# Attention in a gated block: the outputs of a group in bursts of three and five key blocks instead of four and four

### What does this kernel compute?

```python
attn = jnp.einsum('bhqd,bhkd->bhqk', q, k)
attn = attn + position_bias
attn = attn / SCALE
attn = jax.nn.softmax(attn, axis=-1)
y = jnp.einsum('bhqk,bhkd->bhqd', attn, v)
y = y.transpose(0, 2, 1, 3).reshape(B, Tq, C)
return y @ W_proj
```

### What does the change do?

A constant splits the key blocks of a group's outputs: the first burst of `outputs` takes three key blocks and the second takes the other five. Nothing else is moved: the places of the two bursts among the turns and scores, the banks and all waits stay.

```diff
+        FIRST_KEYS = NKT // 2 - 1
...
                     turn(h, h3, t - 13, 0)
-                    outputs(h, g - 3, range(0, NKT // 2))
+                    outputs(h, g - 3, range(0, FIRST_KEYS))
                     turn(h, h3, t - 13, 1)
                     turn(h, h3, t - 12, 0)
                     turn(h, h3, t - 12, 1)
...
                     if h == H and g == 1:
 
-                        outputs(h, g - 3, range(NKT // 2, NKT))
+                        outputs(h, g - 3, range(FIRST_KEYS, NKT))
                         turn(h, h3, t - 10, 0)
                     else:
                         turn(h, h3, t - 10, 0)
-                        outputs(h, g - 3, range(NKT // 2, NKT))
+                        outputs(h, g - 3, range(FIRST_KEYS, NKT))
```

### Where does the old version spend its time?

One profiled execution on the slowest core, in us unless ns is written; L12 is line 12 of the kernel. 1 busy time (PEld: TensorE's weight loads), 2 busy tenths in 40 slices (PEclk: granted clock), 3 DMA queues, 4 the chain that ended last, 5 costly groups with the idle time before them and its releaser, 6 DMA issues.

```text
span 2002.1 us, 37466 instructions
## 1 busy us (share of the span) xinstructions
PE 1991.5 (99%) x13939; PEld 1593.9 (80%) x13939; DVE 1568.8 (78%) x2525; ACT 1292.1 (65%) x2327; POOL 995.3 (50%) x995
## 2 busy tenths in 40 slices
PE   9999999999999999999999999999999999999999
PEld 7888877777777777777777777888888888888887
DVE  6454559999999999999999997676776767767773
ACT  3323259999999999999999996564443443433441
POOL 1121227787777877777878777552311312321220
PEclk9999999999999999999999999999999999999999
DMA  8666588555646645555645543883153153234313
GB/s 300 226 208 223 192 249 228 164 124 160 170 149 184 176 125 161 157 164 169 188 140 148 148 143 111 257 302 126 64 182 118 64 174 105 84 126 153 95 64 116
DMA packets 151028, 322.31 MB, mean 161 GB/s; under 512 B 15554, under 2 KB 48578, under 8 KB 149314
## 3 DMA queue, kind: packets, MB, share of 16 engines
q1 hardware_dynamic: 119378, 262.25, 44.2%
q10 hardware_dynamic: 31472, 57.68, 7.8%
HBM read 246.47 MB, written 73.40 MB: 160 GB/s over the span
## 4 chain that ended last, share of the span: by engine, by line
PE 97%; DMA 1%; DVE 1%; SPq 1%; ACT 0%; issue 0%; ACTq 0%; DVEq 0%
PE bank L1537 23%; PE bank L1728 17%; PE bank L1704 15%; PE bank L1422 13%; PE bank L1438 12%; PE bank L1555 12%; PE bank L1621 3%; PE bank L1480 1%; PE bank L1640 1%; DMA y<-y_scr 1%; DMA xin<-x 0%; ACT xs L690 0%; SPq L411 0%; ACT z L858 0%; SPq L296 0%
## 5 line engine op out<-in xcount | busy, mean ns | idle before, releaser
L1082 DVE CUSTOM_DVE_ANT_0 xs<-bank,bias_sb 128x1024 f32<-128x1024 f32 x512 | 609.8, 1221 | 30.3 <-PE bank L1438 29.9
L690 ACT ACTIVATE xs<-xs,exp_bias 128x1024 f32<-128x1024 f32 x512 | 582.4, 1144 | 11.4 <-DVE exp_bias L1082 9.1
L571 POOL TENSOR_SCALAR xs<-xs,inv_sum 128x1024 f32<-128x1024 f32 x512 | 569.8, 1127 | 25.2
L1537 PEld LDWEIGHTS bank<-ident,xs 128*128 128x128 f32 x4096 | 467.7, 140 | 100.8 <-issue 44.7
L1537 PE MATMUL bank<-ident,xs 128*128 128x128 f32 x4096 | 536.2, 274 | 3.3 <-ACT probsT L654 1.7
L1144 DVE COPY probsT<-bank 128x512 f32<-128x512 f32 x512 | 334.5, 685 | 20.4 <-PE bank L1537 20.4
L1438 PE MATMUL bank<-pack 128*128 128x512 f32 x1024 | 347.2, 430 | 0.1
L654 ACT ACTIVATE probsT<-bank 128x512 f32<-128x512 f32 x512 | 289.9, 594 | 74.8 <-PE bank L1537 66.1
L567 POOL TENSOR_TENSOR inv_sum<-row_sum,minus_one 128x2 f32<-128x2 f32 x256 | 179.1, 700 | 217.9 <-ACT xs L690 217.9
L1555 PE MATMUL bank<-probsT,v_sb 128*32 128x256 f32 x4096 | 247.3, 382 | 0.0
L605 POOL TENSOR_TENSOR w_sum<-w_raw,w_sum 128x256 f32<-128x256 f32 x32 | 38.7, 1209 | 315.4 <-DVE wb_lo L1238 315.2
(11 more groups left out here) (152 smaller groups left out, 3114.1 us busy)
## 6 DMA issues: line engine op xcount, KB each, us to landing
bias_sb<-bias SPq DMA_DIRECT2D x128, 512.0 KB, 5.8
pack<-q_scr SPq DMA_DIRECT2D x128, 256.0 KB, 5.7
pack<-k_scr SPq DMA_DIRECT2D x128, 256.0 KB, 6.6
w_raw<-W SPq DMA_DIRECT2D x128, 256.0 KB, 2.7
k_scr<-qk_out ACTq DMA_DIRECT2D x32, 512.0 KB, 3.8
q_scr<-qk_out ACTq DMA_DIRECT2D x32, 512.0 KB, 7.6
w_raw<-W1c SPq DMA_DIRECT2D x32, 512.0 KB, 3.5
xin<-x SPq DMA_DIRECT2D x8, 1024.0 KB, 7.5
```

Source lines behind the costliest of these rows:

```text
L571: pool.tensor_scalar(xs[:, k, :], xs[:, k, :], inv_sum[:, k:k + 1], 0.0, ALU.mult, ALU.add).then_inc(normalised, 1)
L690: act.activation(xs[:, i, :], xs[:, i, :], ACT.Exp, bias=exp_bias[:, i:i + 1], scale=-1.0, accum_out=row_sum[:, i:i + 1]).then_inc(exp_rea ...
L1082: dve.tensor_tensor_reduce(out=xs[:, j % NX, :], in0=scores_bank(j), in1=bias_sb[:, qt, :], scale=-INV_SCALE, scalar=3.4e38, op0=ALU.add, ...
L1537: last = pe.transpose(bank[:, pT_bank(h3, j, half), k * P:(k + 1) * P], xs[:, j % NX, kt * P:(kt + 1) * P], ident[:, :])
```

### What were the times without the change?

| | |
|---|---|
| median of 3 runs | 2004.34 us (2003.98 to 2005.9) |
| the profiled execution | 2004.16 us |
| its span in the profile | 2002.1 us |
| TensorE busy, matmuls | 1991.5 us (99%) |
| VectorE busy | 1568.8 us (78%) |
| ScalarE busy | 1292.1 us (65%) |
| GpSimd busy | 995.3 us (50%) |
| between 300 and 1250 us: TensorE, VectorE, ScalarE, GpSimd busy | 949.24, 897.01, 863.88, 737.85 us |
| granted TensorE clock | 1.000 of full speed |

### What did the forecast say?

The prediction took TensorE to bound the attention stage, with VectorE nearly as full. A 0.15 us stall a group, 0.15 x 60 = 9 us, less 1 us for looser groups, gave 8 us more: 2012 us, range 2002.5 to 2019.

### Faster or slower?

New time over old: 1.0041, so close to no change.

The changed kernel takes 2013.79 us (median of 5 runs, 2012.23 to 2014.35) against 2004.34 us before. The ratio on record is 1.0041, 95% interval [1.003, 1.0052]; the two medians alone give 1.0047. Its profiled execution took 2014.35 us with a span of 2012.3 us.

A forecast was written before the change was run, and what follows sets the result against it.

The forecast's parts named there:

- The change adds no work, and where nothing waits the sum is zero: Between the two bursts: work comes 0.465 us earlier, the second burst gives that back; without waits the sum is zero.
- TensorE bounds the stage, so nothing behind a stall takes it back: Attention stage: TensorE never stops, a group takes 14.87 us, and without idle time a 0.15 us stall stays.
- Only one turn has no room, the third behind the first burst, which waits for VectorE's copy with 0.39 us to spare: Third turn after the first burst: needs the bank VectorE's copy empties; 0.39 us to spare becomes 0.07 us too soon.
- A stall of 0.15 us a group: Third turn after the first burst: 0.07 us too soon plus about 0.08 us release, 0.15 x 60 = 9 us.
- Three terms of the sum: In that stall: third turn 0.86 us behind the burst, a block worth 0.465 us, about 0.08 us for the release.
- the 0.08 of the prediction: Estimated time for the release of the transpose bank after VectorE's copy, about 0.08 us in each group's stall.
- The first and last groups lose less, minus 1 us: First and last groups: some stalls fall out, 60 groups counted; 1 us less for groups with looser timing.
- The two ways to the other side: Rivals to slower (0.63): early copy release, neutral at 2004 us (same 0.27); hidden TensorE stalls removed (faster 0.1).
- the copy's release would come before its recorded end: VectorE's copy before the third turn: early release lets the turn just pass, neutral at 2004 us; chance of same 0.27.
- VectorE's 0.23 us: VectorE's wait before its three copies: would vanish if earlier turns remove TensorE stalls that records hide; chance of faster 0.1.

### Why was the prediction right in direction and size, and wrong in the cause?

**The cause, as measured.** A turn is the transposition of half a tile; turn (6, 0) is the first half of tile 6, and turn (4, 1) the second half of tile 4. With bursts of three and five the attention takes 943.33 us from first to last burst instead of 935.15. No engine does more work: the first burst gives up 0.432 us and the second takes 0.432. Everything between the two bursts comes that much sooner, and finds two inputs that can't: GpSimd's division of tile 6, which turn (6, 0) reads, and VectorE's copy that frees the bank that turn (4, 1) writes. GpSimd's division sets the loss. With the copy alone made 1.15 us sooner the stall behind it vanished and the stage still took 942.90 us, because the other stall grew from 0.05 to 0.10 us; with the division ready sooner (half of tile 5 left undivided) it took 940.69 us; with both 937.10 us; and with both and ScalarE's split of the projection weights moved to another place in the last head 935.84 us. So the copy's wait is worth 0.4 us while the division holds TensorE, and 3.6 us once it doesn't.

**The change adds no work, and where nothing waits the sum is zero: right.** With both waits taken away, a median group of the changed kernel takes 14.851 us, against 14.854 before. Unequal bursts cost nothing in themselves. The two edits that take the waits away, made on the kernel before, left its stage at 935.44 us, so they gain nothing but the waits.

**TensorE bounds the stage, so nothing behind a stall takes it back: right.** TensorE's starts follow one another without a gap in the parts between the stalls (8.871 and 8.868 us a group, before and after). VectorE, some 94% busy, could not use its earlier start: it lost its idle time ahead of the copies (20.4 to 5.3 us) and got it back ahead of the bias additions (30.3 to 59.1 us). The Trainium skill, page "Perfetto Trace Analysis", section "Identifying the Most-Contended Engine", says that the busy time of matmuls is a poor measure of how near TensorE is to what it can do, and names the busy time of its weight loads as one to use instead. The traces agree: from 310 to 1170 us matmul busy is 859.98 us before and 859.80 after, while the weight loads fell from 664.22 to 656.69 us, as a group took 0.8% longer and less work was done in the same time.

**Only one turn has no room, the third behind the first burst, which waits for VectorE's copy with 0.39 us to spare: the failed step.** The wait is there, at that turn, but it is not the only one and not the one that sets the loss. The prediction looked at the bank that a turn writes and not at the tile that it reads. Before the change turn (6, 0) started 0.437 us behind the division of its tile and turn (4, 1) 0.493 us behind the copy, and a turn that really waits starts 0.06 us behind; so the rooms were 0.38 and 0.43 us, and a shift of 0.43 us overruns the first by 0.05 us and only touches the second. The chain that ends in the division starts at ScalarE: exponential of tile 5, then five GpSimd instructions in a row. In such a case list all that each moved instruction waits for, and take the smallest room.

**A stall of 0.15 us a group: too large for that wait, near the truth for the whole.** The copy's wait costs 0.05 us a group and the division's another 0.05; together 0.11 us on the mean of the first 58 intervals, 6.3 us. Three terms of the sum were off the same way and made the stall 0.12 us too long, and a cost was missing. The third turn started 0.93 us behind the end of the burst and not 0.86, because the first transposition after a burst takes 0.166 us to the next one and not 0.109. A block was worth 0.432 us and not 1.86 / 4 = 0.465, because 0.14 us of a burst don't scale with its blocks. The release took 0.06 us; the 0.08 of the prediction rested on no row, and no run shows it. The missing cost: a turn that stops at all pays about 0.05 us to start again.

**The first and last groups lose less, minus 1 us: wrong.** The last five intervals lost most, 1.9 us or 0.38 each. There ScalarE splits weights (0.62 us) in front of tile 7's exponential, which GpSimd needs before it can divide tile 6. With the copy sooner and the division shorter, and this split made elsewhere, 1.5 us of it came back.

**The total.** Predicted 2012 us, 8 us more; measured 2013.79. It came out near by luck: a copy's stall that was taken three times too large stood in for a second wait and for the last head. The stage lost 8.2 us; the other 2 us between the two profiled executions lie ahead of the attention, where TensorE's clock fell for a moment in the one and not in the other.

**The two ways to the other side.** That the copy's release would come before its recorded end did not happen: turn (4, 1) starts 0.063 us behind it. And VectorE's 0.23 us did vanish, but bought nothing, as VectorE waits for TensorE again a few instructions later.

### What carries over to other kernels?

Moving work from one place to another on the engine that bounds is free only as far as the smallest room of any input of what comes sooner, and past that it costs its whole length, as these two steps showed: the first block moved cost 0.12 us a group and the second 0.44. Measure the room as the distance from the end of the producer's record to the start of its consumer, less the distance that a true wait shows (0.06 us here), and do so for every buffer that the moved instruction reads and writes. When two waits stand one behind the other, taking away one may give next to nothing, as the engine only arrives sooner at the other: here 0.4 us for the copy's wait alone, and 3.6 us once the division's was gone.

### What did the runs show of the hardware?

- A turn held by VectorE's copy or GpSimd's division starts 0.06 us after the end of that record (0.063 and 0.060 us at the median, 0.055 us at least). The Trainium skill, page "Perfetto Trace Analysis", section "Per-instruction lifecycle: what the profiler-reported window actually captures", places the waiting and the spreading of a semaphore's update outside the recorded window; the trace agrees, with 0.06 us between the two records here.
- A stop costs more than its length. Transpositions in a row start 0.109 us apart. Where one had to wait, the one behind it starts 0.16 us later (medians of 0.155 to 0.166 in four of these kernels), as it also does after a burst (0.165). So with bursts of two and six turn (6, 0) came only 0.01 us late, and the two turns took 1.029 us instead of 0.965.
- TensorE's clock fell to its lower level (1.2 GHz) in some executions, at about 20 us or at about 303 us of the span. The granted clock of 0.81 over the 9 us below is 9 x 0.19 x 2 = 3.4 us at half the clock. Totals of executions with such a fall lie 1.5 to 2 us higher. The windows view of the kernel with the copy sooner, and then of the changed kernel, from 296 to 310 us (matmul and weight load busy, VectorE, ScalarE, GpSimd, then the granted clock):

```profile
296.00:297.00 1.00, 0.17 (x1) 0.00 (x0) 1.00 (x4) 0.00 (x0) 0.52 (x1) 1.00 0.42 78
...
301.00:310.00 9.00, 7.49 (x45) 6.70 (x46) 6.79 (x12) 6.53 (x12) 4.67 (x5) 0.81 1.03 265
```

```profile
296.00:297.00 1.00, 0.00 (x0) 0.00 (x0) 1.00 (x4) 0.00 (x0) 1.00 (x2) 1.00 0.97 180
...
301.00:310.00 9.00, 7.54 (x63) 6.42 (x66) 8.73 (x17) 8.13 (x15) 5.55 (x7) 1.00 0.94 249
```

TensorE had been idle for over a microsecond around 296 us in both, and the clock fell in the one (0.81) and not in the other (1.00). A second idle stretch follows a few microseconds later, and there they differ. TensorE's timeline, the kernel with the copy sooner and then the changed kernel:

```profile
302.51 0.73 PE L1540 MATMUL bank<-ident,xs 128*128 128x128 f32 x4 [2.05 <-ACT probsT L656]
```

```profile
302.61 0.66 PE L1539 MATMUL bank<-ident,xs 128*128 128x128 f32 x4 [1.46 <-ACT probsT L656]
```

The clock fell there in all four profiles with VectorE's copy sooner, each within a microsecond behind a stop of about 2.05 us, and in none of the four without, whose stop was about 1.46 us long. The length of this stop goes with the fall, but no run tested it by itself; and stops of 1.8 to 2.15 us around 17.5 us stood ahead of a fall in four profiles and were followed by none in three others. So what decides it is open. A step of 2 us in the total is a third to a half of what these edits give back (3.7 us with the shorter division, 5.5 us with both), and so the stage was read by its own time.
